# Fused attention block on eight cores: a prologue in which batch 1 runs inside batch 0's chain

## Chip, cores and metric

The kernel runs on the eight cores of one Trainium2 chip. Each core computes eight of the 64 batch elements with the same program and its own copy of the weights; the cores exchange nothing. The metric is the device time in microseconds of the slowest core. PE is TensorE, DVE VectorE, ACT ScalarE, POOL GpSimd, SP SyncE, which here only issues transfers.

## What is computed

A transformer block on x (64, 256, 320) with a context (64, 77, 192): self-attention, cross-attention and a gated feed-forward layer, each behind a layer norm and with a residual. There are 20 heads of 16 features.

```python
h1 = _ln(x, n1_g, n1_b)
x = _attn(h1, h1, q1, k1, v1, o1_w, o1_b, 20) + x
h2 = _ln(x, n2_g, n2_b)
x = _attn(h2, context, q2, k2, v2, o2_w, o2_b, 20) + x
h3 = _ln(x, n3_g, n3_b)
a, g = jnp.split(h3 @ ff_w1 + ff_b1, 2, axis=-1)
return a * gelu(g) @ ff_w2 + ff_b2 + x
```

`_attn` projects queries, keys and values, takes a softmax of q k / 4 for each head, multiplies by the values and projects again.

## The kernel before

**Arithmetic.** Weights and activations are cut into two f16 parts, high and low (`..._h`, `..._l`), after scaling by powers of two that come from maxima of the weights; a product is three matmuls, high by high, low by high and high by low. The weights are cut on the chip in the prologue: ACT makes the scaled high part, POOL or DVE the low one. W1 is cut in ten blocks (`cut_w1(c)`), each three scaling activations of 256 columns, one copy of 768 to f16, and a subtraction on POOL.

**One batch element.** `layer_norm(k, e)` and `normalise` (DVE, with `rstd` on POOL) make `xhat`; `transposes` (PE), `tr_hi_part` (ACT) and `tr_lo_part` (DVE) give its transposed parts `ah`, `al`. Five products `qk(m, e)` give queries and keys, whose parts `qk_h`, `qk_l` come from ACT or DVE (`qk_parts`); their three-part layout for all heads, `q4` and `k4`, is made by twelve transfers (`spread_qk_whole`, `spread_qk_tail`). The softmax subtracts a true row maximum: `maxima1(n, e)` (PE) computes scores of a pair of heads and `reduce1` (DVE) reduces them, ten times; `max_turn` transposes the maxima, `max_row` (ACT) writes them as one row, and `spread_max` puts the row into `q4`. Then ten `scores1` (PE) and `exps1` (ACT), and five `values1` (PE) with `out_copy` (DVE) into `o_raw`. `spread_out` moves denominators (`den`) and outputs (`o_c`); `reciprocal` (DVE), `spread_rec` (PE), `out_norm` (DVE), `out_hi_part` (ACT), `out_lo` (POOL), `out_proj` (PE) and `residual` (DVE) finish it. Cross-attention goes the same way: `q2`, `kv2`, eight `maxima2`, five `scores2`, `exps2` and `values2`; index `a` is 0 for self- and 1 for cross-attention.

**Order.** Each engine runs its instructions in the order in which its function writes them and waits on semaphores. A step `i` holds the self-attention of batch i, the cross-attention of batch i - 1, the feed-forward of batch i - 2 and the projections and maxima of batch i + 1. Steps from 2 on have one rule. The first steps, in which the feed-forward doesn't run, are written by hand: `step_load`, `step_first` (batch 0's projections, maxima, first scores; the cuts of the attention weights and W2), `step_second` (batch 0's self-attention, W1's maxima, then batch 1's maxima) and `step_third` (batch 1's self- with batch 0's cross-attention, then batch 2's maxima). W1 is cut in the second and third.

**Shared places.** PSUM has four slots of two banks for scores and turns (`slot`, `flat`); `ring` gives each use of a slot the event that frees it and `take` waits for it. `q4` and `k4` exist once, so `spread_qk_whole(e)` waits for all maxima and scores of batch e - 1. W2's raw weights and the probabilities share `probs`, so batch 0's first exponential waits for W2's cut. Two `qk` products use the two banks `ps_f2`.

## Time and profile before

| | before |
|---|---|
| median of 3 runs | 708.88 us (707.47 to 711.47) |
| profiled execution | 709.6 us |
| its span on core 0, the slowest | 708.0 us |
| spans of the other cores | 697.9 to 703.5 us |
| PE busy | 599.3 us, 85% |
| DVE busy | 445.9 us, 63% |
| ACT busy | 319.4 us, 45% |
| POOL busy | 182.3 us, 26% |

Start times below are from the start of core 0's span. A row of a timeline merges instructions of one kind that follow each other; the bracket at its end gives the engine's idle time before it and what ended that. The rows of POOL and of pipelined matmuls are less exact at their ends than the others.

### The profile page before, as it was taken

The numbers are of one execution on the slowest core, as the hardware profiler recorded it, in microseconds if no ns is written. First come the engines' busy times: TensorE is split into PE (matmuls) and PEld (weight loads), VectorE is DVE, ScalarE is ACT, GpSimd is POOL, SyncE is SP. The second block draws the span as 40 slices with busy tenths as digits, with TensorE's granted clock in tenths as the row PEclk, the third lists the DMA queues.
The fourth block names the chain that finished last, engine by engine and source line by source line (L and its number), as shares of the span: only waits on it lengthen the run. The fifth ranks groups of instructions, "written<-read, shape, count | busy, mean of one in ns | idle before, by whom it ended". The sixth has DMA issues, their size and how long they took to land.

```text
span 708.0 us, 17156 instructions; the slowest of 8 cores (697.9 to 708.0 us)
## 1 busy us (share of the span) xinstructions
PE 599.3 (85%) x5820; PEld 423.4 (60%) x5820; DVE 445.9 (63%) x961; ACT 319.4 (45%) x481; POOL 182.3 (26%) x188
## 2 busy tenths in 40 slices
PE   5847856777599998999899989998999889976987
PEld 5613524445346774677567755776577647864776
DVE  3887766567577675777578847785777565431421
ACT  0335623544565237523663366235733672325232
POOL 4037033014421323131114212322231223230322
PEclk9976866896779999999899999999999999999899
DMA  8950130141104111411132012210320020000100
GB/s 232 322 159 6 45 81 5 32 99 52 51 3 105 27 30 44 97 35 30 43 82 53 29 43 71 64 29 25 70 64 29 26 50 9 29 20 12 14 19 20
DMA packets 36900, 40.00 MB, mean 57 GB/s; under 512 B 10840, under 2 KB 31872, under 8 KB 36304
## 3 DMA queue, kind: packets, MB, share of 16 engines
q1 hardware_dynamic: 34416, 29.24, 16.2%
q10 hardware_dynamic: 2400, 9.67, 4.3%
q8 instruction: 50, 0.82, 0.5%
q14 instruction: 34, 0.28, 0.1%
HBM read 16.50 MB, written 2.62 MB: 27 GB/s over the span
## 4 chain that ended last, share of the span: by engine, by line
PE 65%; DVE 12%; issue 8%; DMA 5%; ACT 4%; POOL 2%; SPq 1%; ACTq 1%; DVEq 1%; POOLq 0%
PE ps L1127 37%; PE ps L1348 8%; PE ps L1257 6%; PE ps L1269 3%; PE ps L1120 3%; DMA o_raw<-in_q 3%; DVE m_q L1889 2%; PE ps L1218 2%; PE ps L1229 2%; PE ps L1178 2%; PE ps L1199 1%; DMA probs<-in_w 1%; DVE m_q L1898 1%; DVE o_c L1921 1%; DVE ff_g L1940 1%
## 5 line engine op out<-in xcount | busy, mean ns | idle before, releaser
L1127 PE MATMUL ps<-ah,w 128*128 128x256 f16 x960 | 156.1, 276 | 4.2 <-DVE ah L1813 2.3
L610 POOL TENSOR_TENSOR ff_l<-ff_g,ff_h 128x256 fp32r<-128x256 f32 x80 | 58.6, 733 | 258.4 <-ACT ff_h L894 258.2
L1127 PEld LDWEIGHTS ps<-ah,w 128*128 128x128 f16 x960 | 95.0, 99 | 25.2 <-issue 12.3
L1889 DVE TENSOR_REDUCE m_q<-ps 128x4 f32<-128x1024 f32 x80 | 95.2, 1219 | 18.2 <-PE ps L1178 18.0
L858 ACT ACTIVATE probs<-ps,sc 128x1024 f32<-128x1024 f32 x80 | 86.0, 1109 | 44.6 <-PE ps L1218 44.6
L1127 PE MATMUL ps<-al,w 128*128 128x256 f16 x320 | 88.4, 276 | 0.0
L884 ACT ACTIVATE ff_g<-ps,cvec,sc 128x256 f32<-128x256 f32 x80 | 45.0, 563 | 91.3 <-PE ps L1127 86.3
L1940 DVE SCALAR_TENSOR_TENSOR ff_g<-ps,cvec,ff_g 128x256 f32<-128x256 f32 x80 | 38.6, 483 | 70.0 <-ACT ff_g L884 66.5
L894 ACT ACTIVATE ff_h<-ff_g 128x256 fp32r<-128x256 f32 x80 | 33.3, 416 | 93.3 <-DVE ff_g L1940 91.4
L1348 PE MATMUL ps<-w_h,ff_h 128*128 128x320 f32 x160 | 55.7, 348 | 9.6 <-POOL ff_l L610 9.6
L1849 DVE COPY o_raw<-ps 128x256 f32<-128x256 f32 x80 | 33.6, 422 | 36.7 <-PE ps L1257 19.8
L867 ACT ACTIVATE probs<-ps,sc 77x1024 f32<-77x1024 f32 x40 | 44.4, 1109 | 22.2 <-PE ps L1229 22.2
L1257 PE MATMUL ps<-probs,v 128*32 128x256 f32 x640 | 50.0, 436 | 2.4 <-ACT probs L858 1.2
L1348 PE MATMUL ps<-w_h,ff_l 128*128 128x320 f32 x160 | 49.6, 310 | 0.0
L1348 PE MATMUL ps<-w_l,ff_h 128*128 128x320 f32 x160 | 49.4, 309 | 0.0
L1178 PE MATMUL ps<-k,q 63*128 63x256 f16 x320 | 33.1, 299 | 14.6 <-DVE m_q L1889 12.1
L1218 PE MATMUL ps<-q,k 64*128 64x256 f16 x320 | 36.2, 305 | 6.9 <-DMA q<-m_row 4.1
L569 POOL TENSOR_TENSOR rs<-ve,halfneg 128x2 f32<-128x2 f32 x24 | 16.8, 698 | 89.4 <-DVE ve L1787 89.4
L1348 PEld LDWEIGHTS ps<-w_h,ff_h 128*128 128x128 f32 x160 | 30.4, 190 | 12.4 <-issue 11.6
L596 POOL TENSOR_TENSOR o_l<-o_c,o_h 128x512 f16<-128x512 f32 x16 | 18.5, 1155 | 74.3 <-ACT o_h L874 74.3
L1898 DVE TENSOR_REDUCE m_q<-ps 128x6 f32<-128x462 f32 (+1 forms) x64 | 33.3, 554 | 3.8 <-PE ps L1199 3.0
L1127 PE MATMUL ps<-ah,wqkv_h 128*128 128x256 f16 x120 | 34.9, 291 | 0.7 <-issue 0.4
(192 smaller groups left out, 1225.9 us busy)
## 6 DMA issues: line engine op xcount, KB each, us to landing
w<-in_w ACTq DMA_DIRECT2D x3, 1152.0 KB, 26.0
o_c<-o_raw SPq DMA_DIRECT2D x16, 192.0 KB, 3.7
x_in<-in_x SPq DMA_DIRECT2D x8, 320.0 KB, 3.0
xb<-in_x SPq DMA_DIRECT2D x8, 320.0 KB, 3.0
out<-late SPq DMA_DIRECT2D x8, 320.0 KB, 2.2
q<-qk_h SPq DMA_DIRECT2D x16, 128.0 KB, 2.6
o_c<-o_raw SPq DMA_DIRECT2D x16, 128.0 KB, 3.7
q<-q_h SPq DMA_DIRECT2D x16, 128.0 KB, 2.1
```

What stands on the lines that cost most here:

```text
L610: nc.gpsimd.tensor_tensor(ff_l[:, m % 2], ff_g[:, m % 2], ff_h[:, m % 2].bitcast(f32), ALU.subtract).then_inc(ffl_done.sem, 1)
L858: nc.scalar.activation(probs[:, T % NP, :], flat[s][:, :], ACT.Exp, scale=sc[:, E1:E1 + 1]).then_inc(exp_done[0].sem, 1)
L867: nc.scalar.activation(probs[0:J, g, :], flat[s][0:J, :], ACT.Exp, scale=sc[0:J, E2:E2 + 1]).then_inc(exp_done[1].sem, 1)
L884: nc.scalar.activation(ff_g[:, m % 2], ps_ff1[m % 2][:, N:2 * N], ACT.Gelu, scale=sc[:, D3:D3 + 1], bias=cvec[:, C_W1 + NM + m:C_W1 + NM + ...
L1127: last = mm(dst, lhs, rhs, start=(n == 0), stop=(n == len(pairs) - 1))
L1178: last = mm(flat[s][:, (2 * h + q) * N:(2 * h + q + 1) * N], q4[64 * h:64 * h + 63, n, q * P:(q + 1) * P], k4[64 * h:64 * h + 63, n, :], s ...
L1218: last = mm(flat[s][:, (2 * h + k) * N:(2 * h + k + 1) * N], k4[64 * h:64 * h + 64, T, k * P:(k + 1) * P], q4[64 * h:64 * h + 64, T, :], s ...
L1257: last = mm(dst[32 * r:32 * r + 32, 0:N], v1[:, k, 4 * g + r, :], probs[:, T % NP, (2 * h + k) * N:(2 * h + k + 1) * N], start=(k == 0), s ...
L1348: last = mm(ps_f2[q][:, 0:D], lhs, rhs, start=(m == 0 and n == 0), stop=(m == NM - 1 and n == 2))
L1889: V.tensor_reduce(m_q[0][:, :, n, :], flat[s].rearrange("p (g k) -> p g k", k=N), AX.X, ALU.max, negate=True).then_inc(max_red.sem, 1)
L1898: V.tensor_reduce(m_q[1][:, h, T0:T0 + nt, :].rearrange("p t q -> p (t q)"), banks[h][:, 0:nt * KT * J].rearrange("p (g k) -> p g k", k=J) ...
L1940: V.scalar_tensor_tensor(ff_g[:, m % 2], ps_ff1[m % 2][:, 0:N], cvec[:, C_W1 + m:C_W1 + m + 1], ff_g[:, m % 2], ALU.add, ALU.mult).then_in ...
```

## The change

The first batch gets query and key buffers of its own: its queries go to `q42`, which belongs to cross-attention, and its keys to `k4_first`, which lies over `x1` and `xb2`. Batch 1's transfers so no longer wait for batch 0's maxima and scores. POOL fills one buffer more. `cv_rep` moves from `x1` to `o_c1`. The slots of the whole prologue stand in one list, `prologue_slots`, and `claim(name)` waits for the use before. All three hand-written steps are put in a new order on each engine:

- `step_first`: ACT issues W2's load ahead of the high parts 3 and 4 and of the first key transfers; W1's bias rows are split in three between the maxima, and `values(0)` stands between them; the layer norm and normalising of batch 1 come among and behind batch 0's reductions; POOL does `rstd(0, 1)` ahead of its subtractions.
- `step_second`: batch 1's `qk` come between batch 0's first scores, its maxima between the later ones. Then follow batch 1's values, the transposes of batch 2, and batch 1's scores with batch 2's `qk`, and among these batch 0's `out_proj`, transposes and `q2`.
- `step_third`: batch 0's cross maxima, with the first maxima of batch 2, `spread_rec(0, 1)` and `out_proj(0, 1)` behind them, then the cross scores with the rest of batch 2's maxima, and at the end `values(2)`, `out_proj(1, 0)` and the first scores of batch 2.

SP's transfers follow this order in a `prologue()` of their own. Two loads of the exponent table's marker instruction fall away. Steps from 2 on are unchanged.

```diff
-        x_in, xb1, x1, xb2 = (sb(n, [P, KT, D], f32) for n in ("x_in", "xb1", "x1", "xb2"))
+        x_in, xb1 = (sb(n, [P, KT, D], f32) for n in ("x_in", "xb1"))
+        x_mid = sb("x_mid", [P, 2 * KT, D], f32)
...
+        k4_first = x_mid[:].rearrange("p a b -> p (a b)").bitcast(f16).rearrange("p (t n) -> p t n", t=NT)
+        def queries_of(e):
+            return q42 if e == 0 else q4
+        def keys_of(e):
+            return k4_first if e == 0 else k4
...
+            uses += [(("rb", 0, 0), 1, o_norm[0], 0, 1), (("mt", 0, 1), 0, mt_row[0], 1, 1), (("v", 1), 2, v_copied, 1, KT),
...
                 sp.wait_ge(qk_lo.sem, qk_lo.at(e, 2))
-                sp.wait_ge(max_done.sem, max_done.at(e - 1))
-                sp.wait_ge(st_done[0].sem, st_done[0].at(e - 1))
+                if e > 1:
+                    sp.wait_ge(max_done.sem, max_done.at(e - 1))
+                    sp.wait_ge(st_done[0].sem, st_done[0].at(e - 1))
...
+            def prologue():
...
+                spread_qk_whole(1, True)
+                spread_qk_tail(1, True)
+                load_ctx(1)
+                spread_out(0, 0)
+                load_x(3)
+                spread_max(0, 1)
+                spread_k2(0)
+                load_xb(1)
+                spread_q2(0)
+                spread_qk_whole(2, True)
+                spread_qk_tail(2, True)
+                spread_out(0, 1)
+                spread_max(1, 0)
+                load_xb(2)
+                spread_q2(1)
+                spread_out(1, 0)
+                spread_k2(1)
+                spread_max(0, 2)
...
             def step_first():
 
+                rstd(0, 1)
                 cut_attn(0)
+                cut_attn(1)
+                w2_lo_part()
+                cut_attn(2)
+                cut_attn(3)
                 add_bias(0, 0)
-                w2_lo_part()
-                for n in range(1, 4):
-                    cut_attn(n)
-                rstd(0, 1)
...
+            def claim(name):
+                s, prior = pro[name]
+                if prior:
+                    freed, e, count = prior
+                    pe.wait_ge(freed.sem, freed.at(e, count))
+                return s
...
+                for T in range(4, NT):
+                    scores1(T, 0, claim(("st", 0, T)))
+                    if T % 2:
+                        g = T // 2 - 1
+                        values1(g, 0, take_pv(0, g, 0, streams_of(0), pv_of[0]))
+                    maxima1(T - 4, 1, claim(("max", 1, T - 4)))
...
+                max_turn(0, 1, flat[claim(("mt", 0, 1))])
+                values(1, claim(("v", 1)))
+                transposes(0, 2, flat[claim(("tr", 0, 2))])
```

**ACT, start: W2's load and the first keys.** `probs<-in_w2` is the load, `k4` or `x_mid` the key buffer of batch 0. Before:

```order
L404 DMA k4<-qk_h 32x4x512
L409 DMA k4<-qk_h 32x2x256
L409 DMA k4<-qk_l 32x2x256
L409 DMA k4<-qk_h 32x2x256
L746 DMA probs<-in_w2 128x3200
```

After:

```order
L874 ACTIVATE qk_h<-ps,cvec 128x256 x3
L817 DMA probs<-in_w2 128x3200
L874 ACTIVATE qk_h<-ps,cvec 128x256 x2
L457 DMA x_mid<-qk_h 32x4x512
L457 DMA x_mid<-qk_l 32x4x512
L457 DMA x_mid<-qk_h 32x4x512
```

The load has moved from behind the six key transfers to ahead of them.

**PE, third step: batch 0's cross scores (`77x256`) and batch 1's output projection (`wo1`).** Before, the cross scores and `values2` stand ahead of `spread_rec(0, 1)` (`rec_part0`):

```order
L1229 MATMUL ps<-q42,k42 77x256 x4
L1269 MATMUL ps<-probs,v2 32x256 x4
...
L1269 MATMUL ps<-probs,v2 32x256 x4
L1127 MATMUL ps<-rec_part0,sel 128x64 x36
L1178 MATMUL ps<-k4,q4 128x256 x4
L1127 MATMUL ps<-rec_part1,sel 128x64 x36
L1178 MATMUL ps<-k4,q4 128x256 x4
L1127 MATMUL ps<-wo1_h,o_h0 128x320
```

After:

```order
L1301 MATMUL ps<-vecs,m_q1 20x128 x2
L1271 MATMUL ps<-k4,q4 128x256 x4
L1222 MATMUL ps<-rec_part0,sel 128x64 x36
L1271 MATMUL ps<-k4,q4 128x256 x4
L1222 MATMUL ps<-wo1_h,o_h0 128x320
...
L1322 MATMUL ps<-q42,k42 77x256 x4
L1271 MATMUL ps<-k4,q4 128x256 x4
L1322 MATMUL ps<-q42,k42 77x256 x4
L1362 MATMUL ps<-probs,v2 32x256 x4
```

The projection `out_proj(0, 1)` now stands ahead of all cross scores.

**SP, end of the prologue: `spread_out(1, 0)` (`den1`) and `spread_q2(1)` (`q42<-q2_h`).** Before:

```order
L477 DMA den1<-o_raw1 80x1x64
L478 DMA o_c1<-o_raw1 64x3x256
L479 DMA o_c1<-o_raw1 64x2x256
L480 DMA o_c1<-o_raw1 64x256
L409 DMA q4<-qk_h 32x2x256 x2
...
L427 DMA xb1<-in_x 128x640
L404 DMA q42<-q2_h 32x4x512 x2
L404 DMA q42<-q2_l 32x4x512
L409 DMA q42<-q2_h 32x2x256 x2
L409 DMA q42<-q2_l 32x2x256
L468 DMA q4<-m_row0 1x10x256 x2
```

After:

```order
L480 DMA xb1<-in_x 128x640
L457 DMA q42<-q2_h 32x4x512 x2
L457 DMA q42<-q2_l 32x4x512
L462 DMA q42<-q2_h 32x2x256 x2
L462 DMA q42<-q2_l 32x2x256
L534 DMA den1<-o_raw1 80x1x64
```

The cross-attention outputs of batch 0 have moved from ahead of batch 1's `q2` transfers to behind them.

## Rows read from the trace of the kernel before

**Rows 1.** The page's first line.

```profile
span 708.0 us, 17156 instructions; the slowest of 8 cores (697.9 to 708.0 us)
```

**Rows 2.** Busy time by stretch: length, each engine (instructions), PE's granted clock, DMA share, GB/s.

```profile
43.20:191.70 148.50, 103.52 (x938) 57.05 (x939) 102.69 (x202) 72.28 (x108) 45.64 (x31) 0.76 0.20 53
191.70:257.00 65.30, 62.33 (x642) 42.83 (x643) 46.95 (x104) 30.42 (x42) 14.91 (x17) 0.90 0.21 51
```

**Rows 3.** The chain of waits in the first step: start, length, what.

```profile
42.15 8.23 DMA probs<-in_w
...
65.06 0.67 POOL rs L569
67.29 0.90 PE ps L1120 x6
```

**Rows 4.** Timeline of PE: start, length, engine, line, operation [idle before].

```profile
65.32 0.39 PE L1218 MATMUL ps<-q,k 64*128 64x256 f16 x4
...
111.75 0.37 PE L1127 MATMUL ps<-ah,wq_h 128*128 128x256 f16 x1 [2.09 <-DVE ah L1813]
...
123.56 0.39 PE L1218 MATMUL ps<-q,k 64*128 64x256 f16 x4
...
128.22 0.46 PE L1199 MATMUL ps<-k,q 63*128 63x77 f16 x12 [1.34 <-DMA q<-q_l]
...
142.66 0.41 PE L1229 MATMUL ps<-q,k 64*77 64x256 f16 x4
...
191.71 0.61 PE L1218 MATMUL ps<-q,k 64*128 64x256 f16 x4 [3.82 <-DMA q<-m_row]
```

**Rows 5.** The chain of waits again, steps two and three.

```profile
71.97 1.82 PE ps L1127 x8
...
75.74 0.98 PE ps L1127 x8
...
97.42 4.44 PE ps L1127 x16
...
153.68 2.46 DMA den<-o_raw
...
159.16 2.08 PE ps L1127 x36
```

**Rows 6.** Timeline of DVE.

```profile
43.79 11.41 DVE L1889 TENSOR_REDUCE m_q<-ps 128x4 f32<-128x1024 f32 x10 [0.37 <-PE ps L1178]
...
93.16 0.95 DVE L1921 TENSOR_TENSOR o_c<-o_c,ps 128x768 f32<-128x768 f32 x1
...
102.09 0.89 DVE L1930 SCALAR_TENSOR_TENSOR x<-ps,sc,xb 128x640 f32<-128x640 f32 x1 [3.44 <-PE ps L1127]
...
116.97 2.35 DVE L1889 TENSOR_REDUCE m_q<-ps 128x4 f32<-128x1024 f32 x2 [4.11 <-PE ps L1178]
...
120.54 0.87 DVE L1777 BATCH_NORM_STATS2 stats<-x_in 128x6 f32<-128x320 f32 x2
...
183.55 1.26 DVE L1856 SCALAR_TENSOR_TENSOR q_l<-ps,cvec,q_h 128x256 f16<-128x256 f32 x3
```

**Rows 7.** Groups of instructions, 43 to 192 us: count, busy us, mean ns, idle before.

```profile
L1601 DVE TENSOR_REDUCE late<-w 128x3 f32<-128x768 f32 x9 | 8.2, 943 | 0.0
L858 ACT ACTIVATE probs<-ps,sc 128x1024 f32<-128x1024 f32 x20 | 21.6, 1111 | 12.8 <-PE ps L1218 12.8
```

**Rows 8.** Timeline of ACT: one block of W1's cut.

```profile
181.89 1.29 ACT L774 ACTIVATE w<-w,gs 128x256 f32<-128x256 f32 x3
183.86 0.84 ACT L780 ACTIVATE w<-w 128x768 f16<-128x768 f32 x1 [0.68 <-POOL w L557]
```

**Rows 9.** Timeline of SP: issues of `spread_q2` and `spread_max`.

```profile
126.04 0.59 SPq L409 DMA_DIRECT2D q<-q_l  x1
...
184.94 1.19 SPq L404 DMA_DIRECT2D q<-q_h  x2
...
188.80 1.63 SPq L468 DMA_DIRECT2D q<-m_row  x2
```

More of the change, by code:

```diff
@@ L500, in step @@
                 if QKV in on:
[L501 to L503 removed]
+                    spread_qk_whole(i + 1, True)
                 if CROSS in on:
@@ L529, in _ @@
             sp.wait_ge(filled.sem, filled.at(0))
-            for i in range(-1, B + 3):
+            prologue()
+            for i in range(2, B + 3):
                 step(i)
@@ L1415, in step_first @@
-                max_turn(0, 0, flat[take(tab, ("mt", 0), -1)])
-                values(0, take(tab, ("v", 0), -1))
-                bias_w1_rows()
-                scores1(0, 0, take(tab, ("st", 0), -1))
-                normalised_input(-1)
+                claim("rows")
+                for n in range(3):
+                    maxima1(2 + n, 0, claim(("max", 0, 2 + n)))
+                    bias_w1_rows(n)
+                maxima1(5, 0, claim(("max", 0, 5)))
+                maxima1(6, 0, claim(("max", 0, 6)))
@@ L1420, in step_first @@
+                values(0, claim(("v", 0)))
+                maxima1(7, 0, claim(("max", 0, 7)))
+                maxima1(8, 0, claim(("max", 0, 8)))
                 bias_w1_turn()
+                maxima1(9, 0, claim(("max", 0, 9)))
             def step_second():
-                tab = ring(streams_of(0), before_of(0))
-                def maxima(*which):
-                    for n in which:
-                        maxima1(n, 1, take(tab, ("max", n), 0))
-                attention(0)
+                max_turn(0, 0, flat[claim(("mt", 0, 0))])
@@ L2045, in step_second @@
+                out_norm(0, 0, pro["rb", 0, 0][0])
                 scales_put(2)
                 w1_constants()
-                out_norm(0, 0, tab["rb", 0][0])
-                maxima(0, 1, 2, 3)
-                residual(0, 0, 2)
+                copy_values(1, pro["v", 1][0])
+                tr_lo_part(0, 2, flat[pro["tr", 0, 2][0]])
+                kv2_parts(0, pro["kv2", 0][0])
+                for m in range(3):
+                    qk_parts(m, 2)
+                residual(0, 0, pro["proj", 0, 0][0])
```

521 lines of the change are left out of this document (325 added, 196 removed).

## Prediction

> **What bounds the kernel now.** The profiled execution took 709.6 us, 1.6 us more than its span [rows 1]; the median of the three runs is 708.88, so I take off 0.7 at the end. The two rows over stretches come first [rows 2]: from 191.7 us on, PE is busy 62.3 of 65.3 us, so a steady step is PE's own, and whatever the prologue saves or loses reaches the end one for one. Between 43.2 and 191.7 us PE is busy 103.5 of 148.5 us and DVE 102.7: no engine is full, and latencies of chains that cross engines set the time. The change rewrites just this stretch. I therefore ask when PE starts the first scores of batch 2 (191.71 now), from landmarks on PE [rows 4]: first maxima of batch 0 at 43.2 (DVE reduces them from 43.79, [rows 6]), its first scores at 65.32, batch 1's first scores at 123.56, cross maxima of batch 0 at 128.22, its cross scores at 142.66, batch 2's scores at 191.71. The chain of waits [rows 3] says why batch 0's first stage is slow: the W2 load, 8.23 us from issue to landing, then POOL's subtractions in a row, and behind them the `rstd` that releases `xhat` of batch 1, so PE transposes only at 67.29.
>
> **The sum, part by part.** I follow the new order of each engine with durations of the old one; each landmark is given against the old.
>
> *Start to the first maxima.* `low_qkv(2)` (1.5 us) now stands between DVE's query/key parts, as the maxima of W_o2 do too: the last part ends 0.9 us later. W2's load is issued by ACT ahead of the first key transfers instead of behind them. Bounds: nothing, or the load's whole 8.23 us less the some 4 us between its issue and theirs. I take 0.4, for DMA has room to catch up, so maxima start at 44.5 (old 43.2). The `rstd` of batch 1 leaves POOL's queue of subtractions: this gains what [rows 3] shows, but DVE and PE decide next.
>
> *Batch 0's maxima.* Ten reductions take 11.4 us [rows 6]. Between them DVE now does the attention scales (1.5), `layer_norm(0, 1)` (1.65: statistics 0.87 [rows 6] and the small operations behind them), constants (2.0, since POOL's subtractions disturb them) and the W1 bias (0.5). `values(0)` stands ahead of `maxima1(7)` on PE: 16 such matmuls took 4.44 us in a slow stretch; eight of a projection took 1.82 and, later, 0.98, a factor near that of the clock's two levels [rows 5], and this costs DVE 2.0 (between 0 and 3). 44.5 + 0.6 + 17.0 + 2.0 = 64.1.
>
> *To the first scores.* Normalising 1.3, two W1 maxima at 0.94 [rows 7], two value copies 0.9, `tr_lo_part` 1.1, then `qk(0, 1)` and `qk(1, 1)` at 1.82 each (slow, [rows 5]): together 8.8: scores of batch 0 at **72.9**, 7.6 late, but with two of batch 1's five projections done.
>
> *Batch 0's chain with batch 1's maxima inside.* Own buffers let the queries and keys of batch 1 travel at once: behind the scores (0.6) ACT alternates three exponentials at 1.11 [rows 7] and three high parts at 0.5, then DVE's low part 0.5: last key part at 78.8; three issues 1.9 and landing 2.1, so batch 1's maxima start at 82.8. From there DVE is the bound: ten reductions 11.4, four copies 1.7, `layer_norm` 1.65, W1 maxima with their scale 2.4, normalising 1.3, reciprocal 1.6, `scales_power` 1.35, together 21.4, and 0.7 for the first matmuls: the last reduction of batch 1 ends at **104.9**, against 119.3 before (it began 116.97 and two took 2.35). That is the change's gain, 14.4 us.
>
> *It is given back in four places.* (1) `values(1)` claims the slot that `scales_turn(2)` wrote and waits for `scales_ready2`, behind `out_norm` and the constants on DVE: 104.9 + 2.5. Then values 3.8 (between 2.0 and 4.4), transposes 1.1, `tr_hi` 0.8, `tr_lo` 1.1, two projections at 0.98 and 0.4 of handovers, all in series: scores of batch 1 at **116.6** (old 123.6).
> (2) In the old order q2 of batch 0 was done by then; now its chain only begins. Its output projection starts at 118.4 (two scores and a projection later), 2.2 long at the higher clock, then from residual to q2 8.4 us (102.09 to 111.75 in [rows 4, 6], less 1.2 for a reduction in between), q2 2.6: 131.8. ACT has an exponential, a W1 cut of 2.3 (1.29 and 0.84, without the wait of 0.68 on POOL) and another exponential ahead of `q2_hi` [rows 8], which ends at 133.5; `q2_lo` 1.3 [rows 6]; six issues on SP 3.8 [rows 9]; landing 1.6 (126.63 in [rows 9] to 128.22). Cross maxima at **140.3**, with PE idle from 136.5 (old 128.2).
> (3) SP has the six transfers of q2 and then the twelve of batch 2's queries and keys, 7.6 us more, ahead of `spread_out(0, 1)`: it is issued at 146.4. Denominator 2.46, reciprocal 1.6, `spread_rec` 2.08 [rows 5], and from `out_norm` to the projection 4.26 (93.16 in [rows 6] to 97.42 in [rows 5]), with handovers: `out_proj(0, 1)` at **157.2** (old 161.7). PE holds `scores2(0, 0)` behind it, though its maxima row landed near 152. The projection takes 4.0, so cross scores start at **161.2**, 18.5 us behind the old 142.66.
> (4) From there ACT runs five exponentials, three W1 cuts, `tr_hi` and then `q2_hi(1)`: 5.6 + 6.7 + 0.8 + 1.2 and 2.1 of waiting, end at 178. POOL's halves of the cuts are hidden by ACT's. Then in series: `q2_lo` 1.3, SP's six issues 3.8, because `spread_out(1, 0)` now stands behind `spread_q2(1)`, denominator 2.5, reciprocal 1.6, `spread_rec` 2.1, the last maxima 0.6 and reduction 1.15, `out_norm` 0.95, `out_hi` 0.85, the cut of W1's last block 2.2, `max_row` 0.4, and 3.0 from that row to scores (188.80 in [rows 9] to 191.71). With handovers of 0.7 this gives 178 + 21.2 = **199.2**. DVE's list from 161 on (six reductions 6.9, five copies 2.1, and one each of the rest) is some 21 us and would be through at 182, so it isn't the bound.
>
> So batch 2's first scores come at 199.2 against 191.7, +7.5, and since PE waits for `residual(1, 0)` and normalising before it transposes batch 3, 0.5 more: **+8.0**. 709.6 + 8.0 = 717.6 for the profiled execution, 716.9 against the median. The two exponent table touches that go (0.2 each) lie in waits.
>
> **Rivals.**
> *Faster: SP and ACT keep up with the third stage.* Speaks for it that 14.4 us were gained by 105, and that 45 of 148.5 us are unused [rows 2]. If `out_proj(0, 1)` didn't hold the cross scores (they could start at 152: 9.2 us), and if `q2_hi(1)` weren't behind three cuts with `spread_out(1, 0)` behind it (6 us), batch 2's scores would come at 184: 709.6 - 7.7 - 0.7 = 701.2. It decides where cross maxima of batch 0 start before 130 instead of 140. Against it stands the order: both are fixed in the queues.
> *No change: PE runs at its higher clock.* The granted clock is 0.76 over the stretch, 0.90 after [rows 2]. At the higher level `values(0)` saves 2.1, `qk` twice 0.8, `values(1)` 1.6, `out_proj(0, 1)` 1.8, `spread_rec` 0.5, sum 7.6: 709.3. Against: PE idles ahead of most of these, and 4.44 was also measured behind a stretch of waits.
> *Slower still: W2's load delays the first keys.* Both are in ACT's queue. If the keys have to wait until all 1.6 MB have gone, maxima start at 48 rather than 44.5: 720.4. It decides where the load lands later than 43.
> The Trainium skill's page "DMA: Bandwidth & Descriptors" (Queues, rings and completion order) says that each DMA engine consumes the descriptors of one issuing engine's ring in order; by that rule the keys do stand behind the load, and the order of ACT's issues agrees with it as far as it goes. By the row of 8.23 us it gives the last rival's 720.4, and without it the forecast's 716.9.
> That the change doesn't do what it says is out: the order shows batch 1's maxima between batch 0's scores.
>
> **How the numbers follow.** Forecast 0.45, faster 0.25, no change 0.15, slower still 0.15. Measurement of this kernel tells 0.5% (3.5 us) from no change. Faster by more: the first rival, 0.25. Within 0.5%: the second with its own spread and a slip of the forecast, 0.17. Slower: 0.58. The sum runs over four long serial chains, each uncertain by some 2 us: 713 to 721 for the forecast alone. The range takes in the slower rival's 720.4 and most of the faster one's: 700 to 721.5.
>
> **What would show it.** In the profile after: batch 0's first scores near 73; its reductions for batch 1 end near 105; first scores of batch 1 near 117; a wait of PE for the q2 transfers near 140; a wait of PE before `out_proj(0, 1)` on POOL's `o_h` with cross scores at 161; SP idle on `q2_lo` while `o_raw1` is ready; batch 2's scores near 199. The forecast is wrong if cross scores start before 152, or if ACT reaches `q2_hi(1)` before 170.

## The result and the profile after

The changed kernel takes 739.67 us in the median of four runs (734.77 to 740.32), against 708.88 for the one before (707.47 to 711.47): a ratio of 1.0421, with a 95% interval of 1.0374 to 1.0468. It is slower, as forecast, but by 4.2% instead of 1.1%, and outside the range of 700 to 721.5. The profiled execution took 734.77 us; its counterpart before took 709.6, so it gives 25.2 us where the working gave 8.0. (One execution of the kernel before, at 762.7 us, is left out: all cores of a die can run some per cent slower in an execution, whatever the kernel, and only undisturbed ones are compared.)

The first line of the page and the two stretches, answering to [rows 1] and [rows 2]. In the second view the columns are stretch, length, busy time of each engine, granted PE clock, DMA share and GB/s:

```profile
span 733.2 us, 17156 instructions; the slowest of 8 cores (726.8 to 733.2 us)
```

```profile
43.20:214.75 171.55, 107.53 (x942) 58.36 (x942) 105.48 (x196) 74.14 (x111) 45.65 (x31) 0.69 0.14 37
214.75:280.00 65.25, 58.95 (x621) 40.57 (x620) 47.94 (x104) 30.12 (x41) 14.72 (x16) 0.92 0.21 50
```

Measured from the same 43.2, the stretch to batch 2's first scores has grown from 148.5 to 171.5 us, while PE's busy time in it grew by 4 us (103.5 to 107.5) and DVE's by 3. So it is mostly waiting that was added. The granted clock fell from 0.76 to 0.69, which may be what the 4 us of PE are.

PE's landmarks on core 0, from its timeline (start, length, line, operation, count, idle time before it and what ended that); they answer to [rows 4] and to the transposes of [rows 3]:

```profile
45.61 1.04 PE L1271 MATMUL ps<-x_mid,q 63*128 63x256 f16 x8 [2.38 <-DMA x_mid<-qk_h]
...
72.78 1.51 PE L1215 MATMUL ps<-vecs,xhat 128*128 128x128 f32 x6 [6.20 <-DVE xhat L1949]
...
80.35 0.61 PE L1311 MATMUL ps<-q,x_mid 64*128 64x256 f16 x4
...
89.96 0.61 PE L1271 MATMUL ps<-k,q 63*128 63x256 f16 x4 [2.94 <-DMA k<-qk_h]
...
118.30 0.42 PE L1222 MATMUL ps<-wqkv_h,ah 128*128 128x320 f16 x1 [2.78 <-DVE gs L1807]
...
127.96 0.39 PE L1311 MATMUL ps<-q,k 64*128 64x256 f16 x4
```

The 6.20 us in front of the transposes are the surprise. DVE's timeline says what it did meanwhile, POOL's what ran beside it:

```profile
52.73 2.36 DVE L1885 TENSOR_SCALAR cvec<-cvec,sc 128x3 f32<-128x3 f32 x1
...
64.64 1.21 DVE L2034 TENSOR_REDUCE m_q<-ps 128x4 f32<-128x1024 f32 x1
65.77 3.46 DVE L1946 TENSOR_SCALAR xhat<-x_in,mv,rs 128x320 f32<-128x320 f32 x2
69.16 3.47 DVE L1949 TENSOR_SCALAR xhat<-x_in,mv,rs 128x64 f32<-128x64 f32 x2
```

```profile
52.46 2.61 POOL L630 TENSOR_TENSOR wkv_l<-probs,wkv_h 128x1280 f16<-128x1280 f32 x1
...
59.74 7.28 POOL L642 TENSOR_TENSOR w_l<-probs,w_h 128x1280 fp32r<-128x1280 f32 x3 [2.70 <-ACT w_h L823]
66.95 2.10 POOL L630 TENSOR_TENSOR wq_l<-o_raw,wq_h 128x960 f16<-128x960 f32 x1
69.02 2.08 POOL L630 TENSOR_TENSOR wo_l<-o_raw,wo_h 128x960 f16<-128x960 f32 x1
71.06 1.52 POOL L667 TENSOR_TENSOR xb<-xb,biases 128x640 f32<-128x640 f32 x1
```

The four normalising operations take 6.9 us, and 6.4 to 7.8 on the eight cores. Each spans about one POOL instruction: the first ends when W2's last subtraction does, the last when the bias addition does. The same holds for one small constant of three elements for each partition, 2.36 us long and over when `wkv_l` is, at 55.07; four constants of one element behind it (0.20 us each) are not held up, though POOL subtracts beside them too.

Reductions aren't held up either. The kernel before shows it: on core 0 DVE reduced three blocks of W1 while POOL subtracted in a row, and they took 0.89 us each. The last two lines are its normalising, behind POOL's last subtraction:

```profile
61.05 2.05 POOL L551 TENSOR_TENSOR wq_l<-o_raw,wq_h 128x960 f16<-128x960 f32 x1
61.06 2.66 DVE L1601 TENSOR_REDUCE late<-w 128x3 f32<-128x768 f32 x3
...
65.90 0.80 DVE L1801 TENSOR_SCALAR xhat<-x_in,mv,rs 128x320 f32<-128x320 f32 x2 [2.17 <-POOL rs L569]
66.62 0.53 DVE L1804 TENSOR_SCALAR xhat<-x_in,mv,rs 128x64 f32<-128x64 f32 x2
```

The median of the eight cores, read from the same rows of each core's timeline, is a steadier measure than core 0, and the experiments are compared by it. It isn't exact: two traces of the changed kernel differ by 1.4 us at batch 2's first scores (213.2, and 214.6 in a repetition below), so less than some 1.5 us there tells nothing by itself. "Transposes (0,1)" are those of batch 1's self-attention, "(0,3)" of batch 3's; "scores 0" and "maxima of 1" name the batch. Times in us; the last two columns are the median of the cores' time from batch 2's first scores to the end, and of their spans:

| kernel | first maxima | transposes (0,1) | scores 0 | maxima of 1 | scores 1 | cross maxima 0 | cross scores 0 | scores 2 | transposes (0,3) | rest | span |
|---|---|---|---|---|---|---|---|---|---|---|---|
| before | 42.0 | 65.7 | 63.9 | 88.8 | 120.0 | 125.1 | 139.4 | 188.1 | 188.6 | 513.1 | 700.1 |
| changed | 45.0 | 72.3 | 79.9 | 89.3 | 126.5 | 151.2 | 172.6 | 213.2 | 216.9 | 517.7 | 729.8 |

Batch 2's first scores are 25.1 us late on the median core, and 4.6 more are lost behind them, most of it where the transposes of batch 3 now follow the scores by 3.7 us instead of 0.5.

### The profile page after: what moved, and what is told of

It is laid out like the page before. It is cut to its first block, busy times and chain, and to the rows that moved or that the text cites. A ratio compares the mean times of both kernels' runs of the same rounds, so it can differ in the third digit from the quotient of the medians.

```text
span 733.2 us, 17156 instructions; the slowest of 8 cores (726.8 to 733.2 us)
## 1 busy us (share of the span) xinstructions
PE 602.7 (82%) x5820; PEld 424.3 (58%) x5820; DVE 451.0 (62%) x956; ACT 321.4 (44%) x484; POOL 184.5 (25%) x189
## 4 chain that ended last, share of the span: by engine, by line
PE 60%; DVE 16%; issue 8%; DMA 5%; ACT 4%; SPq 2%; POOL 1%; ACTq 1%; DVEq 1%; POOLq 0%
PE ps L1222 35%; PE ps L1441 7%; PE ps L1350 5%; DMA o_raw<-in_q 3%; PE ps L1362 3%; PE ps L1215 3%; DVE m_q L2034 3%; PE ps L1271 2%; PE ps L1322 2%; PE ps L1311 1%; DVE xhat L1946 1%; SPq L457 1%; DVE o_c L2066 1%; SPq L462 1%; POOL ff_l L689 1%
## 5 line engine op out<-in xcount | busy, mean ns | idle before, releaser
L1271 PE MATMUL ps<-k,q 63*128 63x256 f16 x280 | 29.8, 300 | 9.8 <-DVE m_q L2034 6.3
L1441 PEld LDWEIGHTS ps<-w_h,ff_h 128*128 128x128 f32 x160 | 30.4, 190 | 12.5 <-issue 11.7
L863 ACT ACTIVATE ah<-ps 128x768 f16<-128x768 f32 x24 | 19.4, 809 | 40.0 <-PE ps L1215 38.5
L1222 PE MATMUL ps<-rec_part,sel 80*128 80x64 bf16 x576 | 23.1, 205 | 15.6 <-DVE rec_part L2059 10.6
## 6 DMA issues: line engine op xcount, KB each, us to landing
o_c<-o_raw SPq DMA_DIRECT2D x16, 192.0 KB, 3.7
```

The costliest lines, as they stand in the source:

```text
L1222: last = mm(dst, lhs, rhs, start=(n == 0), stop=(n == len(pairs) - 1))
L1271: last = mm(flat[s][:, (2 * h + q) * N:(2 * h + q + 1) * N], queries_of(e)[64 * h:64 * h + 63, n, q * P:(q + 1) * P], keys_of(e)[64 * h:64 ...
L1441: last = mm(ps_f2[q][:, 0:D], lhs, rhs, start=(m == 0 and n == 0), stop=(m == NM - 1 and n == 2))
```

## The experiments

### First group: each suspected loss alone

**POOL waits for DVE's normalising.**

```diff
@@ POOL, step_first @@
                 cut_attn(1)
+                after_norm(0, 1)
                 w2_lo_part()
```

> The changed kernel, with one wait added on POOL: behind the attention cuts 0 and 1 it waits until DVE has normalised batch 1 before it subtracts W2's low parts. Nothing else differs. In the changed kernel the four xhat operations take 6.9 us (1.33 before the change) while POOL subtracts in a row. Theory A, DVE's normalising is held up by POOL's subtractions: xhat takes 1.3 to 1.6 us, PE transposes batch 1 near 67.4 instead of 72.8, and the time falls by 4.5 to 5.5 us (734.5 against the changed kernel's 739.7). Theory B, xhat is late for another reason (clock, the table of waits): xhat stays at 6 us or more and nothing is gained. Theory C, the loss is real but covered later, because POOL ends its cuts only near 80: transposes at 67.4, batch 2's first scores within 1 us of 214.75, no change in the time.

Ratio 1.0161 (1.012 to 1.0201) against the kernel before; 732.8 us, where the changed kernel took 739.7. (The kernel before has no such wait at this place: there batch 1's `rstd` stands last in POOL's row, so POOL has nothing left to subtract when DVE normalises.) DVE and POOL on the slowest core, 4:

```profile
63.13 1.22 DVE L2035 TENSOR_REDUCE m_q<-ps 128x4 f32<-128x1024 f32 x1
64.26 0.80 DVE L1947 TENSOR_SCALAR xhat<-x_in,mv,rs 128x320 f32<-128x320 f32 x2
64.97 0.54 DVE L1950 TENSOR_SCALAR xhat<-x_in,mv,rs 128x64 f32<-128x64 f32 x2
```

```profile
65.71 7.24 POOL L642 TENSOR_TENSOR w_l<-probs,w_h 128x1280 fp32r<-128x1280 f32 x3 [10.10 <-DVE xhat L1950]
```

Normalising takes 1.3 us again. On the median core the transposes move from 72.3 to 65.5 and batch 2's scores from 213.2 to 203.5. Theory A holds, and the size is above what it said (4.5 to 5.5): 6.8 us at the transposes, 9.7 at batch 2's scores. Of both, 0.9 us is there already at the first maxima (44.1 for 45.0), ahead of the edit; 2.6 us are gained between the transposes and batch 1's scores, and this run doesn't say by what. POOL stood idle for 10 us, and no landmark is later for it; theories B and C fall. It also shows what the rest of the forecast was worth, on core 0, for which it was made: batch 0's scores at 72.9 (forecast 72.9), batch 1's at 116.9 (116.6), cross maxima at 141.4 (140.3), cross scores at 162.9 (161.2) and batch 2's scores at 203.0 (199.2).

**W2's load behind the keys.**

```diff
@@ ACT, step_first @@
-                load_w2()
                 for m in range(3, 5):
                     qk_hi_part(m, 0)
                 spread_first_keys(0)
+                load_w2()
```

> The changed kernel with the W2 load issued by ACT behind the six transfers of the first keys, as before the change. Theory A, the load delays the keys: the last key transfer, issued at 42.16, lands 1.0 to 1.5 us earlier, the first maxima start at 44.2 instead of 45.61, and the time falls by about 1 us; ACT's W2 cut (58.34) does not start later, since the load has 14 us. Theory B, the keys are late because DVE's last low part is (38.2): first maxima stay within 0.3 us of 45.6 and the time does not move.

Ratio 1.0207 (1.014 to 1.0274), from two executions (737.6 and 733.9 us). First maxima at 40.6 on the median core instead of 45.0, transposes 68.1 for 72.3, batch 2's scores 210.0 for 213.2. Theory A, with three times its size at these landmarks. The profiled execution ends no earlier for it (spans of 729.9 and 729.8 us): behind batch 2's scores it takes 521.0 us for 517.7, and nothing here explains that. The view of DMA issues, median time from issue to landing, of the changed kernel (core 0) and of this one (core 1, its slowest):

```profile
probs<-in_w ACTq DMA_DIRECT2D x1, 1600.0 KB, 9.5
q<-qk_h SPq DMA_DIRECT2D x2, 128.0 KB, 7.8
x_mid<-qk_h ACTq DMA_DIRECT2D x2, 128.0 KB, 5.4
```

```profile
probs<-in_w ACTq DMA_DIRECT2D x1, 1600.0 KB, 6.8
x_mid<-qk_h ACTq DMA_DIRECT2D x2, 128.0 KB, 2.7
```

In the changed kernel the load is issued at 34.12 and lands at 43.6, and the first key transfer, issued at 38.30, at 43.7: it landed with the load. The rule of the Trainium skill's page "DMA: Bandwidth & Descriptors" (Queues, rings and completion order), by which one engine's ring is served in order, agrees with this. SP's query transfers, in another engine's queue, took 7.8 us as well, for 3.0 on the same core with the load issued behind, so the load slows more than what is queued behind it. How much of the keys' delay is the order in the queue, and how much the sharing of the DMA engines, isn't shown.

**The output transfers ahead of q2's on SP.**

```diff
@@ SP, prologue @@
+                spread_out(1, 0)
                 spread_q2(1)
-                spread_out(1, 0)
```

> The changed kernel with the four transfers of batch 0's cross output ahead of batch 1's q2 transfers in SP's queue. In the changed kernel q2's go out from 195.47, the output's from 199.52, though the last copy that they wait for ends at 195.68. Theory A, place 4 of the prediction: the issue moves to 195.8, 3.7 us earlier, and so do the denominator, spread_rec(1, 0) and batch 2's first scores (211.0 instead of 214.75): the time falls by 3 to 3.7 us. Theory B, DVE's reductions and ACT's cuts end last there: scores of batch 2 move by under 1 us and the time stays. Theory C: q2 of batch 1, now 2.7 us later, is what is wanted next, and the gain is lost at the cross maxima behind 222.

Ratio 1.026 (1.0217 to 1.0303). From cross scores to batch 2's scores 39.8 us for 40.6 on the median core: 0.8 gained of the 3.7 of theory A, so B. On core 0 the denominator is issued at 194.42 instead of 199.52, but in DVE's row two reductions and the statistics of batch 3 still stand ahead of its reciprocal. In the changed kernel (first line) DVE had waited only 1.02 us for the denominator there:

```profile
201.71 0.55 DVE L2052 RECIPROCAL rec<-den 80x64 f32<-80x64 f32 x1 [1.02 <-DMA den<-o_raw]
```

```profile
197.27 0.88 DVE L1922 BATCH_NORM_STATS2 stats<-x_in 128x6 f32<-128x320 f32 x2
...
199.17 0.54 DVE L2052 RECIPROCAL rec<-den 80x64 f32<-80x64 f32 x1
```

**The output projection behind the cross scores.**

```diff
@@ PE, step_third @@
-                out_proj(0, 1, claim(("proj", 0, 1)))
                 scores2(0, 0, claim(("st2", 0)))
                 maxima1(4, 2, claim(("max", 2, 4)))
                 scores2(1, 0, claim(("st2", 1)))
+                out_proj(0, 1, claim(("proj", 0, 1)))
```

> The changed kernel with the output projection (0, 1) on PE behind the first two cross scores instead of ahead of them. Theory A, place 3 of the prediction (the projection holds the cross scores, and they are on the path): cross scores start near 166, when their maxima row has landed, instead of 174.4, and most of the 8 us reaches the end, 5 us or more. Theory B, the path runs through the projection itself (residual, xhat, transposes, q2): cross scores start near 166, but residual (174.7), transposes (183.1) and batch 2's scores move by under 1.5 us, and so does the time.

Ratio 1.0239 (1.0199 to 1.0279). Cross scores start at 166.1 instead of 172.6, so the projection did hold them; batch 2's scores stay at 212.9 (213.2). Theory B. Core 0:

```profile
167.20 0.65 PE L1322 MATMUL ps<-q,k 64*77 64x256 f16 x4 [0.77 <-DVE o_c L2066]
...
181.09 1.51 PE L1215 MATMUL ps<-vecs,xhat 128*128 128x128 f32 x6 [3.51 <-DVE xhat L1949]
```

The scores are 7 us earlier, the transposes (181.09 for 183.12) still wait for `xhat`, that is for the projection, its residual and its normalising.

The kernel before ran at 720.7 us beside this group and at 707 to 710 beside the others, the third of which ran on the same chip. Why is not known, nor whether these four kernels were slowed too, so their ratios can't be set against 1.0421; the landmarks inside a run carry the argument.

### Second group: the losses together

**The changed kernel again**, on the chip of this group.

> The changed kernel as it is, on the chip of the other runs of this group, so that its landmarks on all eight cores stand beside theirs. If the lateness is the order's own, the median core repeats the first trace of it: first maxima 45.0, transposes of batch 1 72.3, first scores of batch 0 79.9, of batch 1 126.5, cross maxima 151.2, cross scores 172.6, scores of batch 2 213.2, and the time is 3 to 4.2% above the kernel before. If the chip or the execution made it, these move by several us in either direction.

Ratio 1.0452 (1.0392 to 1.0512), 740.34 us. Median landmarks 45.2, 72.3, 79.8, 127.4, 151.9, 174.2, 214.6: the lateness comes again on another chip, so it is the order's own.

**Both edits** (POOL's wait and the W2 load, as above).

> The changed kernel with both edits of the first group that moved a landmark: POOL's wait for DVE's normalising of batch 1, and the W2 load behind the first keys. On the median core the wait alone brought batch 2's first scores from 213.2 to 203.5, the load alone to 210.0. Theory A, two separate losses in series: they add, first maxima near 40.7, transposes near 61.5, first scores near 69, batch 2's first scores near 200, and the time is 10 to 12 us below the changed kernel. Theory B, one covers the other (POOL's cuts, late by the wait, or ACT's W2 cut now hold the first exponentials): scores of batch 2 no earlier than 203.

730.41 us, ratio 1.0309 (1.0243 to 1.0376). First maxima 41.0, transposes 64.3, scores of batch 0 71.8, of batch 2 202.8. They don't add: 8 us at the first scores where the two gave 6.8 and 4.3, and 10.4 to 11.8 at batch 2's scores. Against the run with POOL's wait alone, moving the load gains 3.1 us at the first maxima (41.0 for 44.1), but only 1.2 at the transposes and 0.7 at batch 2's scores (202.8 for 203.5). The transposes came at 64.3, not 61.5; on core 5 PE still waits 0.78 us for `xhat` there, though normalising takes 1.3 us, so what stands ahead of normalising on DVE ends last. Nearer to A in time, to B in landmarks.

**Six small moves more**: the exchange on SP of the first group, and these.

```diff
@@ DVE, step_first @@
                 scales_of_attn()
+                phase_b_constants()
...
                 reduce1(2, 0, pro["max", 0, 2][0])
-                phase_b_constants()
@@ DVE, step_second @@
-                out_norm(0, 0, pro["rb", 0, 0][0])
                 scales_put(2)
                 w1_constants()
+                out_norm(0, 0, pro["rb", 0, 0][0])
@@ POOL, step_third @@
                 rstd(1, 1)
+                after_norm(1, 1)
                 for c in range(4, 9):
                     cut_w1(c)
+                rstd(0, 3)
                 out_lo(1, 0)
                 cut_w1(9)
-                rstd(0, 3)
@@ DVE, step_third @@
                 reciprocal(1, 0)
+                normalise(0, 3, 1)
                 reduce1(9, 2, pro["max", 2, 9][0])
...
                 residual(1, 0, 3)
-                normalise(0, 3, 1)
```

> As the last, and six small moves: the output transfers ahead of q2's on SP, the attention constants ahead of POOL's first cut, the W1 constants ahead of out_norm, a POOL wait for normalising (1, 1) ahead of W1's cuts, and rstd and normalising of batch 3 ahead of the last maxima instead of behind the residual. Theory A, what is left of the loss is DVE standing still while POOL subtracts (2.2, 1.0 and 1.5 us) and the late normalising (transposes of batch 3 follow the scores by 3.7 us, 0.5 before the change): scores of batch 2 near 195.5 and transposes 1 us behind them, so that the time is 1 to 1.5% above the kernel before. Theory B, the chains in series of the third stage set the time whatever DVE does: scores of batch 2 stay at 199 to 200, transposes at 201 or later.

723.55 us, ratio 1.023 (1.0158 to 1.0301). Transposes of batch 1 at 61.8 (64.3), scores of batch 2 at 200.7 (202.8), transposes of batch 3 1.8 us behind them (3.7), and the rest at 513.3, as before the change. Of the 7 us that theory A gave at batch 2's scores 2 came: the 2.5 us gained at the transposes have shrunk to 0.3 by batch 1's scores (115.8 for 116.1). One of the moves does what it was meant for: on core 0 PE waits 1.52 us instead of 2.78 for W1's constants before `values(1)`. Between the theories, nearer to B.

**q2's chain pulled forward**, on top; DVE and ACT take the matching parts in the same order, with `cut_w1(0)` behind q2's high part, and the slots in PSUM are given out anew to fit.

```diff
@@ PE, step_second @@
                 values(1, claim(("v", 1)))
+                out_proj(0, 0, claim(("proj", 0, 0)))
                 transposes(0, 2, flat[claim(("tr", 0, 2))])
...
                 scores1(3, 1, claim(("st", 1, 3)))
+                transposes(1, 0, flat[claim(("tr", 1, 0))])
...
                 scores1(4, 1, claim(("st", 1, 4)))
+                q2(0, claim(("q2", 0)))
```

> As the last, with q2's chain of batch 0 pulled forward: the output projection (0, 0) right behind values(1), its residual and normalising ahead of batch 2's projections on DVE, transposes (1, 0) behind the fourth score and q2 behind the fifth, the W1 cut behind q2's high part. Theory A, place 2 of the prediction (q2's chain begins too late): batch 1's first scores come 2 to 2.5 us later, cross maxima 3 us earlier than in the last kernel, and batch 2's scores 3 us earlier. Theory B, PE and ACT are as busy there as they can be: cross maxima move by under 1 us and batch 2's scores too.

719.66 us, ratio 1.0147 (1.009 to 1.0204). Scores of batch 1 1.6 us later (117.4), cross maxima 1.6 earlier (138.7), cross scores 2.8 earlier (160.6), batch 2's scores 2.0 earlier (198.7). Theory A in sign and order, with half to two thirds of its size at the last two; the intervals of the two ratios overlap. This is the best version of the new order that was run; it is still slower than the kernel before.

### Third group: the same pieces from the other side

**The self output ahead of the tail transfers**, on top of the last; on PE and DVE `max_turn(1, 0)`, `spread_rec(0, 1)`, `reciprocal(0, 1)` and `out_norm(0, 1)` stand ahead of batch 2's first maxima.

```diff
@@ SP, prologue @@
                 spread_qk_whole(2, True)
+                spread_out(0, 1)
                 spread_qk_tail(2, True)
-                spread_out(0, 1)
```

> The last kernel of the second group (all edits, q2's chain pulled forward) with batch 1's self output ahead of the five tail transfers of batch 2's queries and keys on SP, and spread_rec (0, 1) and out_norm ahead of batch 2's first maxima on PE and DVE. There its denominator was issued at 147.18 on core 0, though the last copy that it waits for ended at 143.5. Theory A, place 3 of the prediction in another form (the path between cross maxima and batch 2's scores begins with SP's queue ahead of the output transfers): the issue moves up by 3.2 us, the residual (0, 1) and batch 2's first scores by 3, and the time is 716.5. Theory B: the maxima of batch 2, 3 us later, are wanted next and the last of them holds max_turn (0, 2): scores of batch 2 stay within 1 us of 198.7.

719.93 us, ratio 1.0155 (1.0117 to 1.0193). Cross scores 1.9 us earlier relative to the cross maxima, batch 2's scores unchanged (198.9 for 198.7). Theory B: the 1.9 us taken out of one chain are lost in the next.

**The old kernel with the W2 load ahead of the keys**, and `low_qkv(2)`, for which the load waits, behind `qk_parts(0, 0)` on DVE.

```diff
@@ ACT, step_first @@
                 for m in range(3):
                     qk_hi_part(m, 0)
+                load_w2()
                 for m in range(3, 5):
                     qk_hi_part(m, 0)
                 spread_first_keys(0)
-                load_w2()
```

> The kernel before, with the W2 load issued by ACT between the high parts of the first queries and keys, ahead of the key transfers (the third part of wqkv's low half on DVE moves up with it, since the load waits for it): this piece of the change alone. Theory A, the load's transfers are served ahead of the keys' in ACT's queue: the first maxima of batch 0, at 42.0 on the median core, start 3 to 4 us later, batch 0's first scores too, and the time rises by 2.5 to 4 us. Theory B, they share the engines and the keys lose 1 us or less: maxima at 43, POOL has W2 8 us earlier, its subtractions are done earlier, and the time falls by 1 to 2 us.

Ratio 1.001 (0.9986 to 1.0034): no change. First maxima 1.7 us later (43.7), scores of batch 0 2.0 later (65.9), but batch 1's scores at 120.2 (120.0) and batch 2's at 187.7 (188.1). Neither size was right: the keys do land later, and in the old order the two microseconds are made up before batch 1's scores. In the new order the same piece was worth 3.2 us at batch 2's scores, and 0.7 once POOL waited.

**The old kernel without POOL's waits**; those behind `rstd(0, 2)` and `rstd(0, 3)` go too.

```diff
@@ POOL, step_second @@
                 rstd(1, 0)
-                after_norm(1, 0)
@@ POOL, step_third @@
                 rstd(1, 1)
-                after_norm(1, 1)
```

> The kernel before with POOL's four waits for DVE's normalising (1, 0), (0, 2), (1, 1) and (0, 3) taken out, another piece of the change alone. Theory A, DVE's normalising stands still while POOL subtracts: of the four, those with a W1 cut behind rstd stretch from 1.3 us to 2.8 or more, and since they are on the path, batch 2's first scores come 1.5 to 4 us later. Theory B, POOL gets further ahead and ACT's cuts, which wait for it, gain what DVE loses: batch 2's scores within 0.7 us of 188.1.

Ratio 1.0053 (1.0032 to 1.0073), batch 2's scores at 192.0 for 188.1. Of these 3.9 us, 1.0 is there already at batch 1's first maxima (89.8 for 88.8), ahead of the first wait taken out, so some 2.9 belong to the edit: theory A. DVE on core 0:

```profile
103.62 2.01 DVE L1797 TENSOR_SCALAR xhat<-x,mv,rs 128x320 f32<-128x320 f32 x2
...
121.80 1.86 DVE L1797 TENSOR_SCALAR xhat<-x_in,mv,rs 128x320 f32<-128x320 f32 x2
...
168.87 1.91 DVE L1797 TENSOR_SCALAR xhat<-x,mv,rs 128x320 f32<-128x320 f32 x2
```

Three places at 1.9 to 2.0 us for 0.80 with the waits, beside a bias addition of POOL in the first two and a cut of W1 in the third. So this deletion of four waits, which the change makes too, costs some 3 us and 0.5% by itself in the old order.

**The old kernel with rstd ahead of POOL's subtractions.**

```diff
@@ DVE, step_first @@
                 scales_of_attn()
+                phase_b_constants()
+                layer_norm(0, 1)
                 for n in range(NT):
                     reduce1(n, 0, tab["max", n][0])
-                phase_b_constants()
-                layer_norm(0, 1)
-                w1_maxima(0, 3)
                 normalise(0, 1, -1)
+                w1_maxima(0, 3)
@@ POOL, step_first @@
+                rstd(0, 1)
                 cut_attn(0)
                 add_bias(0, 0)
+                after_norm(0, 1)
                 w2_lo_part()
...
-                rstd(0, 1)
```

> The kernel before with batch 1's statistics and the attention constants ahead of batch 0's ten reductions on DVE, its rstd first in POOL's queue, normalising straight behind the reductions, and POOL waiting for it ahead of W2's subtractions. The chain that rows 3 show (W2's load, POOL's subtractions, rstd, normalising, transposes) is cut. Theory A, what comes next is the first score itself, which PE issues ahead of the transposes: the transposes move from 65.7 to 64.5 on the median core, the first scores stay at 64 or go up by 1 for the 2.5 us that now stand ahead of the reductions, batch 2's scores move by 1 us or less, and the time is the same. Theory B, the chain was the bound: all landmarks from the transposes on are 2 us or more earlier, and the time is 0.3% or more below.

Ratio 1.0037 (1.0011 to 1.0063): slightly slower. The transposes follow the first score by 0.3 us, but that score comes at 66.9 instead of 63.9, and batch 2's at 189.6 (188.1). So the chain of [rows 3] ended last only by a little; what is put ahead of the ten reductions costs more. (The 1.5 us at batch 2's scores are no more than two traces of one kernel differ by.) Theory B falls. A is right that the score comes next, but not in its numbers: the transposes came at 67.2, not 64.5.

### The buffers alone

**The old order with the first batch's own buffers**: `queries_of`, `keys_of`, `x_mid`, `k4_first` and the moved `cv_rep` as in the change; nothing is reordered.

> The kernel before with the first batch's own query and key buffers (the q2 buffer, and the two tiles that batch 0's residual uses later) and nothing else of the change: every engine's order stays as it was, only SP no longer waits for the last score of batch 0 before it sends batch 1's queries and keys. Theory A, the buffers themselves are worth nothing in the old order: the transfers leave at most 1 us earlier, because batch 1's last low part is ready only then and the output's denominator behind them waits for its own last copy; batch 1's maxima, behind spread_rec on PE, start within 1 us of 88.8 and batch 2's scores within 0.7 us of 188.1. All of the changed kernel's loss is then its order. Theory B, the keys' landing starts the maxima: they start 2 us or more earlier, and batch 2's first scores follow by 1 us or more. Theory C, the buffers cost something (the q2 transfers of batch 0 wait for its own scores, the tiles collide with the residual): scores of batch 2 later by 1 us or more.

Ratio 1.0027 (0.9999 to 1.0056), about the 0.5% that can be told apart at its upper end. On the median core batch 1's maxima start at 92.0 (88.8) and batch 2's scores come at 189.9 (188.1): outside theory A's 1 and 0.7 us, not theory B's direction, and as theory C has it, though none of C's reasons is shown. The cores fall into two kinds. PE's clock over the stretch from 65 to 77 us, of core 0 and of core 1 (columns: stretch, length, PE busy and its matmuls, granted clock, DMA share, GB/s):

```profile
65.00:77.00 12.00, 10.70 (x124) 1.00 0.10 34
```

```profile
65.00:77.00 12.00, 9.42 (x66) 0.63 0.00 1
```

Core 0 is granted the full clock and issues 124 matmuls, core 1 gets 0.63 and issues 66; batch 0's first scores had started at 63.1 and 65.7, and batch 1's maxima then start at 88.1 on the one and at 95.2 on the other. The kernel before has the same two kinds of core (0.72 on core 0, 1.00 on cores 1 and 4). In this run five of the eight cores are below 0.9 there; in the four traces of the old order with the old buffers (the kernel before and the three versions of it in the third group) three of 32 are. That speaks for the buffers as the cause, but it is one execution of each, and how they would do it isn't shown. What it does tell: the buffers bring no gain in the old order, and their cost, if any, is about 2 us at batch 2's scores (1.8 measured).

## Why the forecast was right in sign and wrong in size

The sum on core 0, step by step. "Forecast" and "measured" are the lengths of the steps:

| step | forecast | measured | missed by |
|---|---|---|---|
| start to first maxima | 44.5 | 45.6 | +1.1 |
| to the last reduction of batch 0 | 19.6 | 20.2 | +0.6 |
| to batch 0's first scores | 8.8 | 14.5 | +5.7 |
| to batch 1's first maxima | 9.9 | 9.6 | -0.3 |
| to the last reduction of batch 1 | 22.1 | 24.6 | +2.5 |
| to batch 1's first scores | 11.7 | 13.4 | +1.7 |
| to the cross maxima of batch 0 | 23.7 | 24.7 | +1.0 |
| to its cross scores | 20.9 | 21.8 | +0.9 |
| to batch 2's first scores | 38.0 | 40.3 | +2.3 |
| to the transposes of batch 3, beyond the old 0.5 | 0.5 | 3.2 | +2.7 |
| from there to the end, against before | 0 | -1.0 | -1.0 |

Together +17.2, which is 25.2 less 8.0. (The working adds up as written, but for 0.2 us in place (2), where the terms give 131.6 and not 131.8.)

**The step that failed is "normalising 1.3" in *To the first scores*.** It took 6.9 us (3.46 and 3.47 in the timeline). In the kernel before, batch 1's `rstd` stood behind all of POOL's subtractions, and DVE could normalise only when POOL had none left. The change puts it ahead of them, so that DVE's four operations run beside them, and the prediction kept the price that they had without such a neighbour. It counted the move as a gain ("this gains what [rows 3] shows"), and gave 2.0 us to the constants "since POOL's subtractions disturb them", but did not carry the same reading to `xhat` two steps later. A wait of POOL for normalising, added to the changed kernel, brings 1.3 us back, and batch 2's scores come 9.7 us earlier (8.8 when set against the first maxima). On core 0 they come at 203.0, so of the 15.6 us by which that landmark had missed its 199.2 no more than 3.8 are left (1.8 us of this gain lie ahead of the wait, at the first maxima). The Trainium skill's page "SBUF — State Buffer" (Who interferes with whom) states the rule: a VectorE operation that runs in a two-port mode, which `tensor_scalar` can enter, and a GpSimd operation exclude each other for a whole instruction, and `tensor_reduce` never contends. The trace agrees with it: operations of 0.31 and 0.44 us take 1.4 to 2.1, about one POOL instruction each, and in the kernel before the W1 reductions stay at 0.89 beside POOL's subtractions.

**The W2 load was weighed and underpriced.** It was given 0.4 us, with the rival at 48 us for the first maxima. The median core started them at 45.0, and at 40.6 with the load behind the keys. So the rival's mechanism is real, with 4.4 us, and by its own sign (the load lands later than 43) it was the one that held: 43.6. That the forecast's landmark came out only 1.1 us early on core 0 is luck, for two misses partly cancel: without the load the maxima start 1.4 us earlier than in the old kernel (40.6 for 42.0), where the working had put them 0.9 later. The rival's price for the end, 3.5 us, was near the 3.2 measured at batch 2's scores; beside POOL's wait only 0.7 of them is left.

**The four places where the gain is given back** came in the forecast order, each 0.9 to 2.3 us longer than its sum. (1), `values(1)` behind the W1 constants, is seen in the trace, where PE waits 2.78 us for them; what it costs at the end was not measured by itself. (2), q2's late chain, is borne out: pulling the chain forward brought the cross maxima 3.2 us nearer to batch 1's scores and batch 2's scores 2.0 us forward. (3) was right in length and wrong in its reason: the projection held the cross scores, but letting them go 6.5 us earlier moved batch 2's scores by 0.3, because the projection itself, with residual and normalising behind it, is the chain. (4) was wrong in its term for SP: the order of `spread_q2(1)` and `spread_out(1, 0)` was given 3.8 us and is worth 0.8, since DVE's own row reaches the reciprocal at 199.17. The forecast had dismissed DVE there ("isn't the bound"). Its 2.3 us of miss lie ahead of that, though: `q2_hi(1)` ends at 193.98 on core 0, 19.6 us behind the cross scores instead of 16.8, and from there to batch 2's scores it is 20.8 us for 21.2.

**Batch 3's normalising** was given 0.5 us and took 3.2. It stands behind the residual and its first two operations again run beside POOL. Moving it ahead of the last maxima brought back 1.9.

**The faster rival** needed the cross maxima before 130; they came at 152.6. **The no-change rival** (clock) would save 7.6 us; the granted clock in fact fell from 0.76 to 0.69, and PE's busy time in the stretch rose by 4 us.

**Where the expected gain went.** Batch 1's maxima did run inside batch 0's chain, and with the POOL wait and the load mended batch 1's scores come at 116.1 on the median core, 3.9 us earlier than before. From there to the cross maxima the old order needs 5.1 us and the new one 24.4, because q2 of batch 0 is made only then. Of the 30 us, some 20 could be won back by edits (740.3 to 719.7). The other 10 are not isolated edit by edit, and their cause stays open. In the old order the buffers alone make 0.3% (1.8 us at batch 2's scores), and the best version of the new order is 1.5% above the old kernel, so it is likely that most of the remainder goes with the order; no run shows it. No version of the new order that was run beats the old kernel.

## What to carry to other kernels

- What kept two engines apart can be an order as well as a wait. For each instruction that a diff moves and each wait that it deletes, list what now runs beside what, and price a short DVE operation of the kind that was held up here (`tensor_scalar` on whole tiles) by the length of one POOL instruction, not by its own. A wait without a data dependence can be what keeps a critical 1.3 us from becoming 6.9.
- Pulling a stage forward gains only until the first thing that it has pushed back is wanted. Here 4 us gained at one landmark cost 19 at the next.
- An engine that holds another up is not yet on the path: the projection held the cross scores for 6.5 us, SP's order held the denominator for 3.7, and batch 2's scores moved by 0.3 and 0.8.

## What the hardware showed that was not expected

- DVE and POOL alternate when both have a queue: four DVE operations of 0.3 to 0.44 us took 1.42 to 2.12 us each, one POOL instruction for each, so short DVE work does not slip in between the long instructions of a POOL row. Reductions and constants of one element for each partition did.
- A 1.6 MB load issued 4 us ahead stretched 128 KB transfers in its own queue to 5.4 us, where they take 2.7 to 3.9 with the load behind them, and those of SP's queue to 7.8 us, where they take 2.7 to 5.4. In the old order the delay of 1.7 us at the first maxima was gone by batch 1's scores; in the new one, where it was 4.4, 3.2 were still there at batch 2's scores (0.7 with POOL's wait).
- Cores that run the same program part at one place: over the 12 us from 65 on, some cores' PE is granted 1.0 of its clock and others' 0.57 to 0.86. On the two cores shown above, of one execution, 7 us lie between their batch 1 maxima, where 2.6 lay between their first scores. One core's landmark is therefore no measure of 2 us; the median of eight is a better one, though it too moved by 1.4 between two traces of one kernel.
